# Score products of two attention heads issued together, in different row groups of TensorE

## What was changed

In layer a the scores of heads n and n+1 (n even) are issued in slot n, and none in slot n+1. In layer b the pairs are n and n+1 with n odd; heads 0 and 15 stay alone. The products of the two heads alternate; they read different partitions (rows 0 to 63 and 64 to 127 in layer a, two of the four groups of 32 in layer b) and write two banks. The wait ahead of a pair is the later of the two banks' waits. Counts of the semaphore follow.

```diff
@@ -218,6 +218,13 @@
         engine.wait_ge(signal.sem, value)
 
 
+def scored(layer, n):
+
+    if layer == "b" and n in (0, H - 1):
+        return [n]
+    return [n, n + 1] if n % 2 == (layer == "b") else []
+
+
 def place(p, n):
 
     return (n + (p.stage[0][0] == "a")) % 3
@@ -485,7 +492,7 @@
         d_full, d_done = shared_pair("d_full", "d_done", 1, **{"pj.1": 1, "out2.1": 1}, qkv=1, kv_sum=1, out1=1, lin_scores=1, out3=1,
                                      out4=1)
 
-        s_full = shared("s_full", a_score=1, b_score=1)
+        s_full = shared("s_full", **{f"{layer}_score.{n}": len(scored(layer, n)) for layer in "ab" for n in range(H)})
         s_max = shared("s_max", a_max=1, b_max=1)
         s_exp = shared("s_exp", 3, a_exp=1, b_exp=1)
         t_full, t_done = shared_pair("t_full", "t_done", 1, a_turn=1, b_turn=1)
@@ -877,10 +884,10 @@
                 product(bank[:, T:2 * T], lambda i: wk_t[:, i, cols], lambda i: h_ta[:, i, :], ND).then_inc(g_full.sem, 1)
 
 
-            def score_bank(p, n):
-
-                pe.wait_ge(s_exp.sem, s_full.at(p, 3 + 1 - place_gap(p, n)))
-                return S_BANKS[place(p, n)]
+            def score_banks(p, heads):
+
+                pe.wait_ge(s_exp.sem, s_full.at(p, 3 + 1 + max(k - place_gap(p, n) for k, n in enumerate(heads))))
+                return [S_BANKS[place(p, n)] for n in heads]
 
             def turn_probs(p, n, tiles):
                 pe.wait_ge(s_exp.sem, t_full.at(p, 3 + 1))
@@ -891,14 +898,18 @@
 
             @part
             def a_score(p, n):
-                if n % 2 == 0:
-                    g_used(p, 1, ("qk_proj", n // 2))
-                bank = score_bank(p, n)
-                rows = slice(64 * (n % 2), 64 * (n % 2) + 64)
+                heads = scored("a", n)
+                if not heads:
+                    return
+                g_used(p, 1, ("qk_proj", n // 2))
+                pair = score_banks(p, heads)
                 for t in range(NT):
-                    last = pe.matmul(bank[:, t * T:(t + 1) * T], qk_t[rows, n // 2, 0, t * P:(t + 1) * P],
-                                     qk_t[rows, n // 2, 1, :], start=True, stop=True)
-                last.then_inc(s_full.sem, 1)
+                    for k, bank in enumerate(pair):
+                        rows = slice(64 * k, 64 * k + 64)
+                        last = pe.matmul(bank[:, t * T:(t + 1) * T], qk_t[rows, n // 2, 0, t * P:(t + 1) * P],
+                                         qk_t[rows, n // 2, 1, :], start=True, stop=True)
+                        if t == NT - 1:
+                            last.then_inc(s_full.sem, 1)
 
             @part
             def a_turn(p, n):
@@ -1009,14 +1020,20 @@
 
             @part
             def b_score(p, n):
-                bank = score_bank(p, n)
-                g, s = divmod(n, 4)
-                rows = slice(32 * s, 32 * s + HD)
-                pe.matmul(bank[:], ident_bf[:], causal_bf[:], start=True, stop=False, skip_group_check=True)
-                pe.matmul(bank[:, 0:P], qk_gt[rows, g, 0:P], qk_gt[rows, 4, 0:P], start=False, stop=True,
-                          skip_group_check=True)
-                pe.matmul(bank[:, T:2 * T], qk_gt[rows, g, P:2 * P], qk_gt[rows, 4, :], start=False,
-                          stop=True, skip_group_check=True).then_inc(s_full.sem, 1)
+                heads = scored("b", n)
+                if not heads:
+                    return
+                pair = score_banks(p, heads)
+                for bank in pair:
+                    pe.matmul(bank[:], ident_bf[:], causal_bf[:], start=True, stop=False, skip_group_check=True)
+                for t, keys in enumerate((P, T)):
+                    for head, bank in zip(heads, pair):
+                        g, s = divmod(head, 4)
+                        rows = slice(32 * s, 32 * s + HD)
+                        last = pe.matmul(bank[:, t * T:t * T + keys], qk_gt[rows, g, t * P:(t + 1) * P],
+                                         qk_gt[rows, 4, 0:keys], start=False, stop=True, skip_group_check=True)
+                        if t == NT - 1:
+                            last.then_inc(s_full.sem, 1)
 
             @part
             def b_turn(p, n):
```

## What the kernel has to compute

```python
# layer a
scores = jnp.einsum('bhid,bhjd->bhij', q * scale, k)      # 16 heads, d = 64
probs = jax.nn.softmax(scores, axis=-1)
attn = jnp.einsum('bhij,bhjd->bihd', probs, v)
...
# layer b, 16 heads, d = 16
scores = jnp.einsum('bhqd,bhkd->bhqk', q, k) / math.sqrt(HD)
mask = jnp.tril(jnp.ones((Tt, Tt), bool))
att = jax.nn.softmax(jnp.where(mask, scores, NEG), axis=-1)
y = jnp.einsum('bhqk,bhkd->bhqd', att, v)
```

## The kernel as it stood

| | |
|---|---|
| time, median of 3 runs | 2842.59 us (2826.58 to 2842.89) |
| profiled execution: own time, span | 2849.5 us, 2847.7 us |
| TensorE (PE) matmul busy | 2588.0 us, 91% |
| TensorE weight load (PEld) busy | 2026.7 us, 71% |
| VectorE (DVE) busy | 2164.0 us, 76% |
| ScalarE (ACT) busy | 1195.3 us, 42% |
| GpSimd (POOL) busy | 535.2 us, 19% |
| chain that ended last | PE 78%, DVE 8%, issue 6%, POOL 3% |
| granted TensorE clock, mean | 0.844 of full |

### One profiled run, no edit

One profiled execution on the slowest core, in us unless ns is written; L12 is line 12 of the kernel. 1 busy time (PEld: TensorE's weight loads), 2 busy tenths in 40 slices (PEclk: granted clock), 3 DMA queues, 4 the chain that ended last, 5 costly groups with the idle time before them and its releaser, 6 DMA issues.

```text
span 2847.7 us, 41529 instructions
## 1 busy us (share of the span) xinstructions
PE 2588.0 (91%) x13861; PEld 2026.7 (71%) x13954; DVE 2164.0 (76%) x3275; ACT 1195.3 (42%) x3645; POOL 535.2 (19%) x486
## 2 busy tenths in 40 slices
PE   5677798999999998989999999989899999999987
PEld 4564576777777686867777776868677777878766
DVE  7965897777788787877878877878778778888621
ACT  3232343443435353534445353535344443535332
POOL 0001013040303031130403030211304030303020
PEclk7777796988989797979889897979798898979666
DMA  5650000000000000000000000000000000000000
GB/s 167 156 139 8 4 1 4 1 9 1 6 5 6 5 1 9 1 9 1 6 4 6 5 6 4 1 9 1 9 1 6 5 6 5 5 1 1 4 4 4
DMA packets 49799, 44.60 MB, mean 16 GB/s; under 512 B 27492, under 2 KB 44772, under 8 KB 49444
## 3 DMA queue, kind: packets, MB, share of 16 engines
q1 hardware_dynamic: 48228, 36.81, 5.0%
q10 hardware_dynamic: 1280, 4.20, 0.6%
HBM read 24.22 MB, written 18.09 MB: 15 GB/s over the span
## 4 chain that ended last, share of the span: by engine, by line
PE 78%; DVE 8%; issue 6%; POOL 3%; DMA 2%; ACT 2%; SPq 1%; DVEq 0%; POOLq 0%; ACTq 0%
PE bank L813 42%; PE bank L684 11%; PE bank L899 9%; PE bank L1018 4%; PE bank L1016 4%; DVE arena L1629 2%; PE bank L761 2%; DVE arena L1618 2%; PE bank L1015 1%; PE bank L1034 1%; DVE negmax L1595 1%; PE bank L773 1%; PE bank L739 1%; POOL rg L1812 1%; ACT arena L1290 1%
## 5 line engine op out<-in xcount | busy, mean ns | idle before, releaser
L813 PE MATMUL bank<-arena 128*128 128x64 f32 (+2 forms) x3200 | 525.5, 303 | 24.6 <-DVE arena L1517 24.6
L1221 ACT ACTIVATE arena<-bank,negmax 128x256 f32<-128x256 f32 (+1 forms) x1024 | 447.5, 446 | 212.5 <-DVE negmax L1595 208.6
L684 PE MATMUL bank<-ident,arena 128*128 128x128 f32 x2470 | 435.1, 312 | 88.4 <-DMA arena<-x0s 20.4
L813 PEld LDWEIGHTS bank<-arena 128*128 128x128 f32 x3200 | 484.1, 222 | 43.4 <-DVE arena L1517 27.1
L684 PEld LDWEIGHTS bank<-ident,arena 128*128 128x128 f32 x2470 | 332.6, 160 | 246.6 <-issue 143.3
L1595 DVE TENSOR_REDUCE negmax<-bank 128x2 f32<-128x512 f32 x512 | 348.7, 684 | 96.9 <-PE bank L1018 67.2
L1227 ACT ACTIVATE arena<-bank 128x512 f32<-128x512 f32 (+1 forms) x512 | 281.0, 549 | 302.0 <-PE bank L684 302.0
L1781 POOL TENSOR_TENSOR rstd<-ve,minus_half 128x2 f32<-128x2 f32 x96 | 67.3, 705 | 1394.6 <-DVE ve L1483 1186.5
L1618 DVE TENSOR_TENSOR arena<-arena 128x2048 f32<-128x2048 f32 x128 | 294.3, 2300 | 6.1 <-DVE arena L1614 3.2
L899 PE MATMUL bank<-arena 64*128 64x256 f32 x1024 | 294.3, 409 | 0.0
L1576 DVE TENSOR_TENSOR arena<-arena 128x2048 f32<-128x2048 f32 x128 | 292.2, 2283 | 0.7
(11 more groups left out here) (212 smaller groups left out, 3926.5 us busy)
## 6 DMA issues: line engine op xcount, KB each, us to landing
x0s<-arena ACTq DMA_DIRECT2D x16, 256.0 KB, 4.6
fc_fold<-arena SPq DMA_DIRECT2D x4, 1024.0 KB, 9.5
pj_fold<-arena SPq DMA_DIRECT2D x4, 1024.0 KB, 9.9
arena<-x0s SPq DMA_DIRECT2D x32, 128.0 KB, 2.4
out<-arena SPq DMA_DIRECT2D x16, 256.0 KB, 2.4
arena<-L_ffn_fc_mix SPq DMA_DIRECT2D x2, 1024.0 KB, 5.6
arena<-L_ffn_pj_mix SPq DMA_DIRECT2D x2, 1024.0 KB, 4.9
arena<-L_ffn_Wq SPq DMA_DIRECT2D x1, 1024.0 KB, 7.1
```

The costliest lines, as they stand in the source:

```text
L684: return pe.transpose(o, i, ident[0:k, 0:k])
L813: last = pe.matmul(o, lhs(i), rhs(i), start=(i == 0), stop=(i == n - 1))
L1221: last = act.activation(probs[place(p, n)][:, t, 0:widths[t]], S_BANKS[place(p, n)][:, t * T:t * T + widths[t]], ACT.Exp, bias=negmax[:, p ...
```

## A guess before measuring

TensorE, busy 91% of the span, was taken to bound the steady rounds. Saving 210 us on its path, less about 130 us given back in waits, left 75 to 80 us off: 2765 us, between 2660 and 2860 us.

## Timing with the edit

Change in run time: -2.9%.

The changed kernel takes 2752.49 us (median of 4 runs, 2744.96 to 2759.81) against 2837.32 us for the kernel before (2826.58 to 2842.89): a ratio of 0.9705 with a 95% interval of 0.9661 to 0.9750, so about 85 us less. The forecast was 2765 us. In the profiled execution the span is 2743.2 us.

A forecast was written before the change was run, and what follows sets the result against it.

The forecast's parts named there:

- The saving per pair: TensorE's scores: 0.85 us less per first-layer pair (128), 0.9 us per second-layer pair (112), 210 us in all.
- the gaps: Idle stretches of TensorE around a score, shared by two heads: 0.33 us saved in the first layer, 0.59 in the second.
- The wait: A pair's second bank needs the exponentials of two slots before, not three: 0.55 us average over 240 pairs, about 130 us.
- The example beside it: Score begun at 1518.33 would have waited 0.9 us for exponentials whose second half ran from 1518.77 to 1519.23.
- part of the wait is merely moved: Of the about 130 us given back in pairs' waits, some was called merely a wait moved forward; no size given.
- TensorE bounds the kernel, VectorE is the next limit: Steady rounds: TensorE busy 91% of the span and 78% of the last chain; VectorE next at 76%.
- The other side: Pairs wait 1 us each, products hardly overlap: 2890 us likely, 2950 at worst; chance 0.14 for slower by over 1%.

## Review

### Why the prediction came out right, and where it did not

The forecast, 2765 us, was 12 us above the measured 2752.5 us. The main cause of the gain is that two products in different row groups of TensorE run almost fully side by side: with both heads of each pair put into the same row group, and all else unchanged, the kernel took 3004.4 us, 252 us more.

- **The saving per pair was mis-sized.** The prediction counted 0.85 us for a pair of the first layer and 0.9 us for one of the second, 210 us in all, as it allowed for an incomplete overlap. The trace shows 1.03 and 1.06 us (a pair takes 1.09 us where one head took 1.06; 1.48 where two heads took 2.54), 251 us in all at full clock. TensorE's busy time fell by 241 us on the pages, and by an estimated 263 us with the 93 masks of the kernel before that have no record.
- **The split of that saving leaned too much on the gaps.** The prediction's idle gaps around a score that two heads share, 0.33 us in the first layer and 0.59 in the second, add up to 108 us, about half of its 210. With both heads in the same row group a pair took 1.92 us against 2.12 for two single heads, and in the second layer 2.13 against 2.54, masks included; that makes 72 us for the sharing and 179 us for the overlap. In the end time the sharing did not show at all: that kernel was at 3004.4 us, 31 us above one that scores single heads with the same wait.
- **The wait came out near, but its size was a guess.** The prediction gave back 130 us because the second bank of a pair must be free one slot earlier. With that wait alone added to the kernel before, it took 140 us more, so the mechanism holds; TensorE's idle time in the changed kernel grew by 136 us on the pages, an estimated 158 us with the missing masks. The average of 0.55 us behind the 130 was not added up from rows, and the example beside it was misread, as shown below. The long cases are those named: an exponential that waits over 4 us for a late maximum now holds a pair for 3.59 us.
- **What holds the saving back is more than that wait.** With maxima and exponentials taken earlier, the pairs waited some 35 us for exponentials instead of 163, and the kernel gained only 18 us, which is not clear of the noise; TensorE then waited for the rotated queries and keys (71.7 us) and for VectorE's results instead. The prediction's remark that part of the wait is merely moved was too weak: once the pairs run, most of it could be taken away and came back as other waits. Which hand-overs between the engines set the end was not settled.
- **"TensorE bounds the kernel, VectorE is the next limit" may be too simple.** With some 255 us of VectorE's adds left out, the kernel before fell from 2842.6 to 2726.1 us by medians, but the interval of the ratio, 0.948 to 1.004, reaches no change, and part of the fall may be a higher clock in those runs. So whether VectorE's work counted before the change stays open. Nor did the short adds set the lost part free: with them the pairs gave 61 us, not more.
- **The other side did not come, and was priced too low.** It needed products that hardly overlap; made so, the kernel took 3004.4 us, 5.8% over the kernel before and beyond the 2890 to 2950 us that the prediction gave for it. By its own terms, 240 us of waits less 100 us of gaps, it should have stood at some 2980 us.

The misread example was a score that began at 1518.33, for which the prediction reckoned a new wait of 0.9 us. It is that of head 11 of the first layer, the second of its pair, which has no slot of its own after the change. Its pair starts with the score at 1514.07, whose second bank comes free with the exponentials that start at 1514.05 and take 0.49 us, so that wait would be some 0.5 us (timeline of the kernel before):

```profile
1514.05 0.49 ACT L1221 ACTIVATE arena<-bank,negmax 128x256 f32<-128x256 f32 x1
...
1514.07 0.73 PEld L899 LDWEIGHTS bank<-arena 64*128 64x128 f32 x4
```

The net came out near in part by luck: saving and give-back were both larger than forecast (241 against 210 us and 136 against 130 us on the pages, an estimated 263 and 158 us with the missing masks), and the two errors offset each other. Their difference, 105 us in the profiles and 85 us by medians, lay close to the 80 us forecast.

### What to carry to other kernels

Products with a short contraction that stand in different row groups are worth interleaving, and the saving can be taken from the trace as nearly the whole cost of the second one. Joining work of two steps moves a buffer's wait one step forward; price that wait by adding it alone to the kernel as it is. Of some 260 us by which TensorE's work got shorter, some 160 us came back here as its idle time, and the largest wait of the trace, 163 us, was worth at most some 18 us when most of it was relieved: price a wait by a run, not by its length.

### What the runs showed of the hardware

- The 32-bit products of two heads, two of 64 rows for each head, cost 1.09 us in separate row groups and 1.92 us in the same one, at the full granted clock. With 16 rows the products of two heads cost 0.85 and 1.50 us.
- Idle time of TensorE was followed by a lower clock. In the changed kernel TensorE was busy at a granted clock of 1.00, idled for 1.5 us with 0.87 over that stretch, and came back at 0.50, the lower of its two levels (1.2 GHz). The clock was still 0.50 behind the 3.59 us wait that followed soon after, and the eight matmuls of a pair's products took 1.65 us instead of 0.92.
- With VectorE's adds cut, the matmuls of the kernel before took 81 us less busy time at a mean clock of 0.876 instead of 0.844. The two profiles are of different chips, so the cause of the higher clock is not shown.
